# A decoder layer on one core: statistics taken in the prologue, places of two groups counted together, the gated sum on TensorE, reordered row dispatches, and extra products on TensorE in the last group's chain

## What was changed

- All four groups' statistics of x are loaded and taken at the start, the last three together; the multiply and the maximum of `bound_drive` become one instruction.
- Groups 0 and 1 get their choices, places and gates in one pass, at group 1's slot (`counted`); first dispatches of group 2 are spread over two slots, and the twelve second dispatches go out in parts of 2, 8 and 2 in different slots.
- 30, 4 and 16 matmuls whose product nobody reads are put on TensorE in three slots of the last group's chain.
- The last two experts' up and down products are interleaved in halves.
- At the end, for groups 1 to 3, TensorE adds both weighted rows to the residual in PSUM by products with diagonal matrices of gates, which ScalarE makes ahead; ScalarE normalises groups 0 to 2, and DVE multiplies by gamma and adds. GpSimd keeps the roots only.

```diff
+def counted(g):
+
+    return range(0, START[2]) if g == 1 else tiles_of(g)
+
...
+def count_at(k, step):
+
+    g = att_at(k, step)
+    return None if g == 0 else g
+
...
 SECONDS_SLOT = FIRSTS_SLOT + 1
+SECONDS_PARTS = {SECONDS_SLOT + 1: range(0, 2), SECONDS_SLOT + 3: range(2, 10), FIRSTS_SLOT + 9: range(10, 12)}
...
 def places_at(k):
     return G - 2 if k == FIRSTS_SLOT else next(
-        (g for g in range(G) if g != G - 2 and att_at(k, 21) == g), None)
+        (g for g in range(1, G) if g != G - 2 and att_at(k, 21) == g), None)
...
     found = []
-    for g in range(G):
+    for g in range(1, G):
         first = next(s for s in range(NS * (G + 3)) if places_at(s) == g)
-        for n in range(SIZES[g]):
-            if k == first + (n // 2 if g < G - 2 else 0):
-                found.append((g, START[g] + n))
+        for n, i in enumerate(counted(g)):
+            if k == first + (n // 2 if g < G - 1 else 0):
+                found.append((g, i))
     return found
...
+FILLERS = {FIRSTS_SLOT + 1: 30, FIRSTS_SLOT + 7: 4, FIRSTS_SLOT + 11: 16}
...
+        by_gate = a[:].rearrange("p k j n -> p (k j) n")
         h = sb("h", [P, H_RING, GW])
         hc = sb("hc", [P, HC_RING, GW])
...
                 if g:
                     v.wait_ge(dve_done, at["hbound", g - 1])
-                link(v.tensor_tensor(z2[:], quad(delta, g), bank[PRE_BANK][:], ALU.mult))
+                do(v.tensor_tensor_reduce(z2[:], quad(delta, g), bank[PRE_BANK][:], 1.0, 0.0, ALU.mult, ALU.max,
+                                          bound[:, g:g + 1]))
                 at["bmax", g] = n[0]
-                do(v.tensor_reduce(bound[:, g:g + 1], z2[:], AX.X, ALU.max))
                 at["boundmax", g] = n[0]
...
-                if (g := pre_at(k, 0)) is not None:
-                    v.wait_ge(ld_x[g], 16)
-                    ln_stats(x_tok, quads(g), g, 0)
+                if k == PRE0:
+                    v.wait_ge(ld_x[0], 16)
+                    ln_stats(x_tok, quads(0), 0, 0)
                 if k == PRE0 + 1:
                     decays()
+                    for p in range(1, PG):
+                        v.wait_ge(ld_x[p], 16)
+                    ln_stats(x_tok, slice(GT, TILES), 1, 0)
                 if (g := pre_at(k, 5)) is not None:
                     split_rows(g)
                 if (g := pre_at(k, 11)) is not None:
...
-                if (g := att_at(k, 19)) is not None:
+                if (g := count_at(k, 19)) is not None:
                     choices(g)
                     if g == G - 1:
                         late_spots(g)
...
-            for q in range(PG):
-                if q == 0:
-                    v.wait_ge(ld_y[0], 32)
-                    for i in range(GT):
-                        do(v.scalar_tensor_tensor(acc[:, i, :], first_y[:, i, :], g2[:, i, 0:1], acc[:, i, :],
-                                                  ALU.mult, ALU.add))
-                    v.wait_ge(dve_done, n[0])
-                for r, src in enumerate((first_y, second_y)):
-                    if q or r:
-                        v.wait_ge(weighted, GT * (2 * q + r))
-                        link(v.tensor_tensor(acc[:, quads(q), :], acc[:, quads(q), :], src[:, quads(q), :], ALU.add))
-                ln_stats(acc, quads(q), q, 4)
-                ln_center(quads(q), 2)
-                at["centered", q] = n[0]
-
+            def sum_stats(q):
+                v.wait_ge(sum_ps, q)
+                for j in range(GT):
+                    do(v.bn_stats(stats[:, q * GT + j, :], bank[q][:, j * P:(j + 1) * P]))
+                v.wait_ge(dve_done, n[0])
+                for j in range(GT):
+                    do(v.bn_aggr(mv[:, q * GT + j, :], stats[:, q * GT + j, :]))
+                v.wait_ge(dve_done, n[0])
+                at["stats", 4, q] = n[0]
+
+            def finish(q):
+                w = affine[:, 2, :].unsqueeze(1).to_broadcast([P, GT, P])
+                v.wait_ge(normed[4], q + 1)
+                link(v.tensor_tensor(acc[:, quads(q), :], acc[:, quads(q), :], w, ALU.mult))
+                link(v.tensor_tensor(acc[:, quads(q), :], acc[:, quads(q), :], x_tok[:, quads(q), :], ALU.add))
+                at["out", q] = n[0]
+
+            v.wait_ge(ld_y[0], 32)
+            for r, t in enumerate((first_y, second_y)):
+                for i in range(GT):
+                    do(v.scalar_tensor_tensor(acc[:, i, :], t[:, i, :], g2[:, i, r:r + 1], acc[:, i, :],
+                                              ALU.mult, ALU.add))
+                v.wait_ge(dve_done, n[0])
+            ln_stats(acc, quads(0), 0, 4)
+            sum_stats(1)
+            sum_stats(2)
+            finish(0)
+            sum_stats(3)
+            finish(1)
+            finish(2)
+            q = PG - 1
+            for j in range(GT):
+                i = q * GT + j
+                do(v.scalar_tensor_tensor(acc[:, i, :], bank[q][:, j * P:(j + 1) * P], mv[:, i, 0:1],
+                                          affine[:, 2, :], ALU.subtract, ALU.mult))
             v.wait_ge(rstd_done[4], PG)
-            ln_scale_add(acc, quads(PG - 1))
-            at["out"] = n[0]
+            ln_scale_add(acc, quads(q))
+            at["out", PG - 1] = n[0]
...
+            for p in range(1, PG):
+                load(x_tok[:, quads(p), :], x[quads(p)].rearrange("b t d -> t b d"), ld_x[p])
             for k, t in enumerate((ln_w, ln_b, ln_gamma, ln_beta, bv)):
                 load(affine[:, k, :], everywhere(t, P), ld_affine)
-            load(x_tok[:, quads(1), :], x[quads(1)].rearrange("b t d -> t b d"), ld_x[1])
             load(fc1raw, fc1_w.rearrange("e (t p) d -> p e t d", p=P), ld_fc)
             load(w1[:], up_w.rearrange("e d f -> d e f"), ld_moe1)
...
             load(ctx_tok[:], ctx.rearrange("b t d -> t b d"), ld_ctx)
-            for p in range(2, PG):
-                load(x_tok[:, quads(p), :], x[quads(p)].rearrange("b t d -> t b d"), ld_x[p])
             load(fc2[:], fc2_w.rearrange("e (t p) d -> p e t d", p=P), ld_fc)
...
             for q in range(PG):
-                if q < PG - 1:
-                    sp.wait_ge(fin_done, 2 * (q + 1))
-                else:
-                    sp.wait_ge(dve_done, at["out"])
+                sp.wait_ge(dve_done, at["out", q])
                 sp.dma_start(out[quads(q)].rearrange("b t d -> t b d"), acc[:, quads(q), :]).then_inc(stored, 16)
...
-                if (g := pre_at(k, 0)) is not None:
-                    inverse_root(quads(g), g, 0)
+                if k == PRE0:
+                    inverse_root(quads(0), 0, 0)
+                if k == PRE0 + 1:
+                    inverse_root(slice(GT, TILES), 1, 0)
...
+                if k in SECONDS_PARTS:
                     pool.wait_ge(dve_done, at["seconds"])
-                    for i in range(START[G - 1]):
+                    for i in SECONDS_PARTS[k]:
                         dispatch(1, i)
...
             for q in range(PG):
-                sl = quads(q)
-                inverse_root(sl, q, 4)
-                if q < PG - 1:
-                    pool.wait_ge(dve_done, at["centered", q])
-                    pool.wait_ge(rstd_done[4], q + 1)
-                    pool.tensor_tensor(acc[:, sl, :], acc[:, sl, :],
-                                       rstd[:, sl].unsqueeze(2).to_broadcast([P, GT, P]), ALU.mult
-                                       ).then_inc(fin_done, 1)
-                    pool.wait_ge(fin_done, 2 * q + 1)
-                    pool.tensor_tensor(acc[:, sl, :], acc[:, sl, :], x_tok[:, sl, :], ALU.add
-                                       ).then_inc(fin_done, 1)
+                inverse_root(quads(q), q, 4)
         @block.scalar
...
+                if e == 0:
+                    act.wait_ge(dve_done, at["gates"])
+                for k in range(2 * GT + 3 * e, 2 * GT + 3 * (e + 1)):
+                    act.activation(by_gate[:, k, :], ident[:], ACT.Copy, scale=g2[:, k // 2, k % 2:k % 2 + 1]
+                                   ).then_inc(diag_done, 1)
+
             copy_expert(0)
...
-                    for i in range(q * GT, (q + 1) * GT) if q or r else ():
-                        act.activation(t[:, i, :], t[:, i, :], ACT.Copy, scale=g2[:, i, r:r + 1]
-                                       ).then_inc(weighted, 1)
+                spread_gates(e)
+
+            for q in range(PG - 1):
+                act.wait_ge(rstd_done[4], q + 1)
+                for j in range(GT):
+                    i = q * GT + j
+                    src = bank[q][:, j * P:(j + 1) * P] if q else acc[:, i, :]
+                    ins = act.activation(acc[:, i, :], src, ACT.Identity, bias=nmr[:, i:i + 1], scale=rstd[:, i:i + 1])
+                ins.then_inc(normed[4], 1)
...
+            def keep_clock(n):
+
+
+                for _ in range(n):
+                    pe.matmul(bank[UP_BANKS[0]][:], selid[:, 0:1].to_broadcast([3 * NROW, P]), rows[:, 0, :],
+                              start=True, stop=True)
+
```

(107 more changed lines are left out.)

2 lines of the change are left out of this document (removed).

## What the kernel has to compute

```
x = x + attn(layernorm(x))        # a selective scan with 16 states, then 4 experts of 512, top 1, then a layernorm
x = x + xattn(layernorm(x), ctx)  # softmax attention of each tile on its own context
x = x + ffn(layernorm(x))         # 8 experts of 512, top 2

# in ffn:
gates, idx = top_k(softmax(x @ wg), 2);  gates = gates / sum(gates)
loc     = cumsum(one_hot(idx), 0) - 1 + offsets      # place of a token in its expert, first choices ahead
keep    = loc_sel < C;  pos = where(keep, idx * C + loc_sel, E * C)
buf     = zeros(E * C + 1, D).at[pos].set(x)         # rows are scattered to the experts' slots
y       = silu(disp @ fc1.T + fc1_b) @ fc2 + fc2_b
combined = sum(gates[..., None] * ybuf[pos], axis=1)
out     = layernorm(hidden + combined) * gamma + beta
```

## The kernel as it stood

| | |
|---|---|
| time before, median of 3 runs | 488.61 us (487.91 to 490.55) |
| profiled execution, its own time | 490.05 us |
| its span | 488.3 us |
| busy: PE, DVE, ACT, POOL | 338.2, 305.1, 259.9, 239.2 us |
| mean granted TensorE clock | 0.89 |
| span by stage (us from start) | prologue to 31.7, scans from there, last down products of the scan's experts end at 328.1, last group's chain to 384.2, experts to 451.2, end |

### One profiled run, no edit

How to read it: one execution, slowest core, us unless ns; L and a number is a source line. 1 busy time by engine, 2 the same in 40 slices (tenths; PEclk the granted TensorE clock), 3 DMA queues, 4 the chain that set the end, 5 groups by cost and what they waited for, 6 DMA issues and landing times. The chain is left out here.

```text
span 488.3 us, 5891 instructions
## 1 busy us (share of the span) xinstructions
PE 338.2 (69%) x1697; PEld 226.8 (46%) x1697; DVE 305.1 (62%) x874; ACT 259.9 (53%) x458; POOL 239.2 (49%) x289
## 2 busy tenths in 40 slices
PE   1317567859899699978869778970528999999000
PEld 1103233436466365645546555670328856777000
DVE  1378999856999899999994452538026212212194
ACT  3545744668886798858616556631314554342150
POOL 4235756434654566454463221416752735546284
PEclk9999999979999899999989997976555999999655
DMA  3999300000000000000000000100120322110432
GB/s 89 316 234 339 106 1 0 1 0 1 0 2 0 2 1 2 0 2 0 1 22 1 3 0 1 34 32 22 44 65 12 87 72 77 49 53 17 135 78 61
DMA packets 29475, 23.97 MB, mean 49 GB/s; under 512 B 5448, under 2 KB 23943, under 8 KB 29440
## 3 DMA queue, kind: packets, MB, share of 16 engines
q1 hardware_dynamic: 27048, 19.50, 14.0%
q0 software_dynamic: 2304, 4.04, 2.5%
q10 hardware_dynamic: 88, 0.03, 0.0%
HBM read 13.73 MB, written 10.52 MB: 50 GB/s over the span
## 5 line engine op out<-in xcount | busy, mean ns | idle before, releaser
L1043 POOL TENSOR_TENSOR yD<-yD,hc 128x512 f32<-128x512 f32 x64 | 84.4, 1319 | 92.8 <-DVE hc L529 85.2
L1368 PE MATMUL bank<-yD,w 128*128 128x512 f32 x128 | 73.4, 658 | 16.4 <-ACT hid L1180 16.0
L494 DVE TENSOR_TENSOR_SCAN h<-a,bank 128x512 f32<-128x512 f32 x64 | 77.7, 1214 | 1.1 <-DVE bank L481 0.4
L1377 PE MATMUL bank<-w,hid 128*128 128x128 f32 x512 | 74.9, 294 | 0.0
L1377 PEld LDWEIGHTS bank<-w,hid 128*128 128x128 f32 x512 | 69.0, 206 | 9.9 <-issue 7.2
L1359 PE MATMUL bank<-rows,selid 99*128 99x512 bf16 x128 | 48.8, 469 | 30.8 <-DVE hc L529 28.8
L1104 POOL DMA_INDIRECT y_rows<-yslot,dest x40 | 38.8, 971 | 32.0 <-DVE yslot L852 22.1
L1180 ACT ACTIVATE hid<-bank,cols 128x512 f32<-128x512 f32 x64 | 43.4, 683 | 16.6 <-PE bank L1368 9.5
L481 DVE TENSOR_TENSOR bank<-bank,u 128x512 f32<-128x512 f32 x64 | 43.7, 683 | 12.3 <-PE bank L1359 11.9
L1031 POOL DMA_INDIRECT slots_in<-xrow,posu x32 | 32.3, 1011 | 32.5 <-DVE locs L674 15.8
L1359 PEld LDWEIGHTS bank<-rows,selid 99*128 99x128 bf16 x128 | 12.7, 106 | 75.5 <-DVE hc L529 57.4
(11 more groups left out here) (227 smaller groups left out, 606.4 us busy)
## 6 DMA issues: line engine op xcount, KB each, us to landing
slots_in<-yslot SPq DMA_DIRECT2D x10, 258.0 KB, 4.3
xe_tok<-slots_in SPq DMA_DIRECT2D x8, 258.0 KB, 2.9
y_rows<-yslot SPq DMA_DIRECT2D x8, 256.0 KB, 4.3
x_tok<-in_x_dram SPq DMA_DIRECT2D x4, 256.0 KB, 4.7
w<-in_L_attn_up_w_dram SPq DMA_DIRECT2D x1, 1024.0 KB
yD<-y_rows SPq DMA_DIRECT2D x4, 256.0 KB, 4.5
xT<-y_rows SPq DMA_DIRECT2D x4, 256.0 KB, 5.6
out_dram<-acc SPq DMA_DIRECT2D x4, 256.0 KB, 2.3
```

The costliest lines, as they stand in the source:

```text
L494: ins = v.tensor_tensor_scan(state_of(k), decay_of(k).rearrange("p j n -> p (j n)"), drive_of(k), 0.0, ALU.mult, ALU.add)
L1043: pool.tensor_tensor(grp(yD, g), grp(yD, g), read_of(k), ALU.add).then_inc(summed, 1)
L1368: pe.matmul(bank[UP_BANKS[f % 2]][:, 0:width(g)], w1[:, e, f * P:(f + 1) * P], grp(yD, g), start=True, stop=True).then_inc(up_ps, 1)
L1377: ins = pe.matmul(bank[DOWN_BANK][:, j * P:(j + 1) * P], hid[:, m % 2, f, j * P:(j + 1) * P], w2[:, e, f, :], start=(f == 0), stop=(f == F ...
```

## A guess before measuring

DVE sets the pace in the scans, TensorE close behind; GpSimd limits the last group's chain. 6.5 + 0.5 + 5.5 + 0.5 + 1 + 3 = 17 us, shaved to 15: 473.5 us, range 468.5 to 480.

## On the chip

Change in run time: -2.5%.

The changed kernel takes 476.43 us (median of 10 runs, 472.81 to 478.8) against 488.58 us (also 10 runs, 487.27 to 490.55); the ratio is 0.9746 (95% interval 0.9719 to 0.9773), so 12.2 us are gone. The profiled execution took 478.0 us with a span of 476.2 us, 1.6 us above its median, as that of the kernel before (490.05 us) lies 1.5 us above its own. Busy time: PE 358.1, DVE 292.1, ACT 263.0, POOL 230.3 us.

A forecast was written before the change was run, and what follows sets the result against it.

The forecast's parts named there:

- its two largest steps: DVE work taken off the scans, 6.5 us, and the next root starting earlier in the last group's chain, 5.5 us.
- Prologue: At the start, idle DVE takes in the statistics; the prologue's own fused maximum gains 0.5 us.
- The scans: During the scans DVE sets the pace; near 11 us of its work removed, counted as 6.5 us with TensorE close behind.
- The last group's chain: Last group: two dispatches instead of twelve precede the bias addition; next root 5.5 us earlier, GpSimd still the limit.
- The fillers: Last group's chain: extra products keep TensorE above the half clock for a while, worth 0.5 us.
- The interleaved experts: End of the experts: row stores start 1.7 us earlier but queue at 1.27 us each, so 1.0 us.
- The end: Very end: gated sums on TensorE, at half clock, remove DVE's adds and three centerings, 3 us.
- The feared cost: Fused multiply-and-maximum several times slower on DVE, 3 us per group, and fillers costing 15 us: 493 us; slower 0.02.

## Review

### Why the prediction was right in its total, and where its steps missed

The kernel fell from 488.6 to 476.4 us; forecast were 473.5 us and a range of 468.5 to 480. By the traces, the main cause of the 12.2 us is DVE work taken off the scans: the changed kernel is 5.1 us ahead when the last group's chain starts (5.1 to 6.9 us in the four traces that are alike up to there), the largest of four parts. This is read from the leads of one trace over the other; no run put all of that work back. Its pieces do not add up: with groups 0 and 1 counted apart, which leaves only the statistics taken at the start, the fused multiply and maximum and the shorter prologue, the kernel is 3.8 us ahead at the last scan and as fast at the end (476.06 us). Next come the adding and normalising at the end, 3.6 us by the two traces (27.1 us from the first gated addition on, now 23.5), the split of GpSimd's twelve row dispatches in the last group's chain, 2.8, and the experts and row stores, 0.7. The gated sum itself was not put back in a run; its share is read from the traces alone.

The total was right without its two largest steps being right. Prologue, scans and the last group's chain were forecast at 13 us together and brought 7.9; the 2 us that the forecast took off its sum, and a range that reached 6.5 us above it, took up the difference.

**The scans: 6.5 us forecast, 7.4 us at their end, but 2.8 of them lost before the last group's chain.** The forecast counted some 11 us of DVE's work and shaved it to 6.5 because TensorE stands close behind. The lead at the last scan was 7.9 us, with 0.5 us from the prologue in it. It did not come evenly: 6.8 us of it came where the kernel before did group 0's places, choices and gates. The step that failed is that it treated the places of both groups as removed DVE work only and did not follow their eight row dispatches. They now go out in a row, 1.27 us each, on GpSimd, ahead of the root of group 2's third layernorm; in the kernel before there were four, and they ended 3.6 us before the statistics of that root. The root started 1.8 us after its statistics, TensorE idled 3.73 us behind it instead of 2.00, and its next products ran at half the clock, 24 of them in 5.00 us against 2.92 with the groups counted apart.

With the two groups counted apart, all else as changed, the kernel took 476.06 us: counting them together earned nothing in net. With both counted together and only four of the dispatches moved behind that root, it took 473.51 us (0.9684 of the kernel before; the changed kernel 0.9746), and the stretch from group 2's attention addition to the last group's last expert addition fell from 17.5 to 13.1 us. So 4.3 us of that stretch hang on where the dispatches stand.

Three things the place of the dispatches does not explain, and they stay open. The kernel before had the half clock in this stretch too, behind only 2.00 us of idling, so the dispatches do not alone decide the clock. In the two kernels with the full clock there (groups apart, four dispatches moved), it was 0.69 and 0.68 in the first of the eight experts, whose up products took 5.40 us and not 3.70; so 1.7 us were lost again. And from the last scan to group 2's attention addition the kernels that count both groups together take 54.9 to 55.2 us (53.5 with the statistics put back), the one that counts them apart 52.1; no run shows why.

The Trainium skill says in "TensorE: Matmul & The Clock Gate", under "Architectural detail: the array is 16× 32×32, not 1× 128×128", that the queue of GpSimd is strictly first in, first out for each of the processors inside it ("GPSIMD is per-Q7 strict FIFO"). The trace agrees: the root whose inputs were ready at 308.1 us started at 309.9, after the eighth dispatch.

**The last group's chain: 6 us forecast with 0.5 for the fillers, 2.8 measured.** The forecast split the twelve dispatches of earlier tokens' rows, so that two stand ahead of the bias addition and ten behind it. Its reading of the profile was right: twelve dispatches held the bias addition and with it the attention addition. With the twelve in one block again the kernel took 479.3 us, and the chain was as long as in the kernel before (61.4 us from the last expert addition to the first expert's rows, before 61.3, changed 58.5). That GpSimd would stay the limit after the split was not so: the attention addition waited 3.82 us for TensorE, and the root of the third layernorm came 4.7 us earlier within the chain, where 5.5 were forecast. The step that failed is that this gain would last: two of the dispatches had been moved behind that root, the load of the early rows waits for all twelve, and in TensorE's order the turning of those rows stands ahead of the last group's counting product. The one-hots were ready at 360.2 us, the product ran at 363.6. With the two exchanged in TensorE's order the kernel took 473.2 us (0.9696 of the kernel before; the changed kernel 0.9746), and the chain was 1.9 us shorter. The forecast also had the second root come 2.5 us earlier, with two of group 2's dispatches moved behind it. It did, but with the twelve in one block this was worth nothing, as sixteen dispatches then stood ahead of the bias as before.

**The fillers: 0.5 us forecast, none measured.** The extra products were to keep TensorE above half clock. Without them the kernel took 476.75 us against 476.43 (ratios 0.9748 and 0.9746). The first thirty end at 329.5 us, TensorE then idles 6.6 us, and the transposes at 336.2 take 1.09 us, as they did before. The last sixteen do raise the clock: the transposes and logits of the last group take 0.63 and 1.06 us instead of 1.09 and 1.87. The 1.3 us are hidden by the load of the early rows; whether they count once the counting product stands ahead of those rows was not run.

**The interleaved experts: 1.0 us forecast, 0.8 measured** (the time from the last expert's rows being added to its bias, until the last row store is issued, fell from 3.85 to 3.01 us; read from the two traces, not from a run).

**The end: 3 us forecast, 3.6 measured.** TensorE began its sums at half clock, as forecast (the first eight in 3.5 us), and reached full clock in the second group of four.

**The feared cost** was that the fused multiply and maximum runs several times slower on DVE. It took 0.69 us and 0.08 us for reading its result, in place of 0.69 and 0.69. The extra products, feared to delay the chain as well, did not: without them the chain is 58.5 us long, as with them. The statistics of x, put back into the groups' preparation, made the kernel 477.6 us: 1.2 us more, which the intervals do not separate from none. They cost 1.3 us of the lead at the 60th scan, but at the last group's last expert addition the trace was 6.3 us ahead, among the 5.1 to 6.9 us of the four kernels that differ from it up to there only in having the statistics at the start. It stays open how much of their 3.8 us of DVE work was on the path, and why the granted clock stood at 1.00 during the last down products only where groups were counted apart or four dispatches moved.

### What to carry to other kernels

When work of an in-order engine is gathered into one place, follow what it sends out as well as what it computes: a burst of issues on a queue that another chain also needs can take back much of what the gathered work saved. After shortening one wait of a chain, look which instruction stands next in the order of the engine that ends it; a product that waits for a load and stands ahead of one that is ready takes the gain back. An idle stretch of TensorE can cost twice, once by itself and once by products that run at half clock behind it; but products that only keep it busy are worth nothing where another wait ends later.

### What the runs showed of the hardware

- The granted clock of TensorE differed between executions in the same place without a difference in the order of the work there. From 58 to 74 us the mean was 0.52 in the changed kernel, 0.50 without the fillers and 1.00 with the twelve dispatches in one block; all three are alike up to the last group. The lead over the kernel before at the 26th scan was 1.6, 2.9 and 3.0 us, so the clock alone does not set it. The kernel before had 1.00 there in its profile. The two levels are 1.2 and 2.4 GHz. The Trainium skill, "TensorE: Matmul & The Clock Gate", "What's actually happening", calls the slower one the default, from which activity releases it. The windows show TensorE busy 10.7 of 16 us at 0.52 in the changed kernel and 11.0 of 16 us at 1.00 with the twelve in one block, so this case does not show what decides the level.
- Twelve columns of the power on GpSimd took 2.30 us, four columns 1.04 us.
- An indirect dispatch of 128 rows took GpSimd 1.27 us from issue to issue (0.97 and 0.30), both for 516-byte rows to the slots and for 512-byte rows at the end.
